# Squares on ScalarE with the second tile's tanh moved up, and the last channels of keys and values side by side in the projection

**Profile.** One profiled execution on the slowest core, in us unless ns is written; L12 is line 12 of the kernel. 1 busy time (PEld: TensorE's weight loads), 2 busy tenths in 40 slices (PEclk: granted clock), 3 DMA queues, 4 the chain that ended last, 5 costly groups with the idle time before them and its releaser, 6 DMA issues.

```text
span 530.3 us, 6885 instructions
## 1 busy us (share of the span) xinstructions
PE 433.3 (82%) x2435; PEld 322.3 (61%) x2435; DVE 423.2 (80%) x837; ACT 230.3 (43%) x333; POOL 290.8 (55%) x282
## 2 busy tenths in 40 slices
PE   5899997688788878788568559998989898989943
PEld 5654544466566656566437437858676867775912
DVE  5777955899999998988257756888989899899653
ACT  0256664533333434331132264456555555465522
POOL 2233511979898888894402434264847484646051
PEclk9999998779888979889759978999999998999975
DMA  8600000000000000000120001000000000100000
GB/s 334 190 0 1 0 2 1 0 0 1 1 0 1 1 0 0 1 0 0 48 110 1 1 0 31 2 7 1 31 1 32 1 30 2 32 0 31 1 30 30
DMA packets 10609, 12.66 MB, mean 24 GB/s; under 512 B 720, under 2 KB 9296, under 8 KB 10576
## 3 DMA queue, kind: packets, MB, share of 16 engines
q1 hardware_dynamic: 9712, 9.77, 5.7%
q10 hardware_dynamic: 864, 2.47, 1.2%
HBM read 8.99 MB, written 3.24 MB: 23 GB/s over the span
## 4 chain that ended last, share of the span: by engine, by line
PE 51%; DVE 29%; issue 10%; ACT 5%; POOL 4%; DMA 1%; ACTq 0%; POOLq 0%; DVEq 0%
PE psum L1137 14%; PE psum L1203 10%; PE psum L1277 7%; DVE arena L778 5%; PE psum L1194 5%; PE psum L1195 4%; DVE arena L804 3%; DVE arena L859 2%; DVE z L601 2%; PE psum L1131 2%; POOL rs L472 1%; PE psum L1281 1%; DVE hid L789 1%; DVE psum L703 1%; DVE arena L715 1%
## 5 line engine op out<-in xcount | busy, mean ns | idle before, releaser
L1277 PE MATMUL psum<-vf_w,arena 128*128 128x192 f32 x396 | 72.9, 335 | 11.8 <-DVE arena L783 9.8
L1277 PEld LDWEIGHTS psum<-vf_w,arena 128*128 128x128 f32 x396 | 65.7, 194 | 15.0 <-DVE arena L783 11.1
L1203 PE MATMUL psum<-arena,id 128*128 128x272 f32 (+1 forms) x240 | 61.3, 405 | 7.7 <-DVE arena L709 7.7
L1194 PE MATMUL psum<-k_all,id 128*128 128x272 f32 (+1 forms) x96 | 39.3, 500 | 29.7 <-DVE arena L715 25.9
L1203 PEld LDWEIGHTS psum<-arena,id 128*128 128x128 f32 x240 | 47.9, 201 | 17.4 <-DVE arena L709 8.5
L1059 ACT ACTIVATE arena<-psum,col,scale 128x512 f32<-128x512 f32 (+1 forms) x54 | 35.9, 745 | 37.6 <-PE psum L1306 37.2
L1048 ACT ACTIVATE arena<-psum,bias 128x512 f32<-128x512 f32 (+1 forms) x54 | 34.9, 652 | 32.9 <-PE psum L1137 32.9
L1194 PEld LDWEIGHTS psum<-k_all,id 128*128 128x128 f32 x96 | 22.8, 248 | 38.3 <-issue 33.8
L470 POOL TENSOR_SCALAR rs<-mv 128x4 f32<-128x4 f32 (+1 forms) x9 | 2.7, 304 | 74.3 <-DVE mv L797 74.3
L778 DVE TENSOR_TENSOR arena<-arena 128x512 f32<-128x512 f32 (+1 forms) x36 | 38.4, 1103 | 1.5 <-ACT arena L1048 1.4
L420 POOL TENSOR_TENSOR arena<-arena 128x1056 f32<-128x1056 f32 x12 | 23.4, 1948 | 27.8 <-DVE psum L674 27.8
(11 more groups left out here) (177 smaller groups left out, 1123.4 us busy)
## 6 DMA issues: line engine op xcount, KB each, us to landing
hid<-txt SPq DMA_DIRECT2D x8, 384.0 KB, 3.7
out<-hid SPq DMA_DIRECT2D x8, 384.0 KB, 2.6
arena<-kf_src ACTq DMA_DIRECT2D x1, 768.0 KB, 7.0
arena<-w SPq DMA_DIRECT2D x1, 768.0 KB, 6.8
arena<-rows SPq DMA_DIRECT2D x1, 672.0 KB, 5.8
arena<-attn_w ACTq DMA_DIRECT2D x1, 576.0 KB, 4.6
vf_w<-vf_src ACTq DMA_DIRECT2D x1, 576.0 KB, 9.4
arena<-tok_w SPq DMA_DIRECT2D x1, 576.0 KB, 11.2
```

The lines of the kernel that those rows point to most:

```text
L1194: pe.matmul(gain[par][:, cols], id32[:], slot(k_all, j)[:, at:at + n], start=True, stop=False)
L1203: mm = pe.matmul(gain[par][:, cols], id32[:], part, start=i == 0, stop=i == 2)
L1277: pe.matmul(ps[:, 0:C], kf[:, g, cols], vf_w[:, g], start=g == 0, stop=g == G - 1)
```

**Old kernel.**

- median of 3 runs: 530.6 us (529.87 to 532.18)
- profiled execution, its time and its span: 532.1 us, 530.3 us
- TensorE (PE) busy: 433.3 us, 82%
- VectorE (DVE) busy: 423.2 us, 80%
- ScalarE (ACT) busy: 230.3 us, 43%
- GpSimd (POOL) busy: 290.8 us, 55%
- squares on VectorE, L778: 36, 38.4 us busy, mean 1103 ns
- 390 to 420 us: TensorE, VectorE, ScalarE busy of 30 us: 26.71, 27.11, 15.53 us
- granted TensorE clock, 300:330 and 360:390: 0.83, 1.00

**Reference program.**

```python
def _ln(x, w, b): ...                     # layer norm over the channels
# attention block
h = _ln(x, ln1_w, ln1_b)
k = h @ Wk_a.T                            # 192 x 192 each
v = h @ Wv_a.T
sr = jax.nn.sigmoid(h @ Wr_a.T)
y = bi_wkv(decay / Tn, first / Tn, k, v)  # scans along the tokens, both ways
x = x + sr * y @ Wo_a.T
h = _ln(x, ln2_w, ln2_b)
kf = jnp.square(jax.nn.relu(h @ Wk_f.T))  # 192 -> 768
x = x + jax.nn.sigmoid(h @ Wr_f.T) * (kf @ Wv_f.T)
# quantized MLP
xq = _quant_act(x0, alpha_a1)
x1 = jnp.einsum('bsd,hd->bsh', xq, wq1)   # 192 -> 768
x1 = jax.nn.gelu(x1 * alpha_w1 * alpha_a1.mean() + b1, approximate=False)
hq = _quant_act(jnp.clip(x1, -10.0, 10.0), alpha_a2)
x2 = jnp.einsum('bsh,dh->bsd', hq, wq2) * alpha_w2 * alpha_a2.mean() + b2
```

**Change tried.** In the last stage the four squares of VectorE (groups 0, 1, 3 and 4; 2 and 5 stay with GpSimd) become activations of ScalarE with the function Square, behind its relus. ScalarE makes the tanh of the second tile ahead of the high half of z, and the second half pair of the hidden values ahead of that tanh; VectorE's order is changed to suit. In the projection one product with 128 weight columns, the last 64 of the keys and the last 64 of the values, takes the place of two with 64 columns each; an even sample has bank 5, an odd one bank 6. Each pair's last channels are stored by two instructions of 64 partitions for the keys and two for the values, in place of one of 128 each.

```diff
+ACT_SQUARES = (0, 1, 3, 4)
...
 # VectorE, projection
-                    dve.wait_ge(vb_done, pair + 1)
-                    V.tensor_scalar(v_all[:, bass.ds(pair + B, 1), IMG:T].rearrange("p a t -> p (a t)"), bank[6][:],
-                                    1 / WSCALE, bias[:, 4:5], ALU.mult, ALU.add).then_inc(v_stored, 1)
+                    dve.wait_ge(kvb_done, pair * 2 + 2)
+                    for half in (0, CB):
+                        V.tensor_scalar(slot(v_all, pair + B)[half:half + CB, IMG:T], bank[6 if half else 5][CB:P],
+                                        1 / WSCALE, bias[CB:P, 4:5], ALU.mult, ALU.add).then_inc(v_stored, 1)
...
 # VectorE, last stage
-            def squares(s, groups):
-                for g in groups:
-                    dve.wait_ge(kf_relu, s.n * G + g + 1)
-                    V.tensor_tensor(kf[:, g, 0:s.nw], kf[:, g, 0:s.nw], kf[:, g, 0:s.nw], ALU.mult).then_inc(kf_ready, 1)
...
-                if now:
-                    squares(now, mine[:2])
...
-                if now:
-                    squares(now, mine[2:])
...
                     round_hidden(last, 0)
+                    round_hidden(last, 1)
 
                 for q in range(QT):
                     if now and q < now.nt:
                         gate(now, q)
                     if last and q == 0:
-                        round_hidden(last, 1)
                         scale_hidden(last, 2)
                     if last and q == 1:
                         round_hidden(last, 2)
+                    if then and q == 1:
+                        low_half(then, halves2, hi2_ready, lo2_ready)
...
                     if then and q == 0:
                         normalize2(then)
-                    if then and q == 1:
-                        low_half(then, halves2, hi2_ready, lo2_ready)
...
 # ScalarE, projection
-                    hold(act, kb_done, pair + 1)
-                    store(slot(k_all, pair + B)[:, IMG:T], bank[5][:], ACT.Identity, 3, k_stored)
+                    act.wait_ge(kvb_done, pair * 2 + 2)
+                    for half in (0, CB):
+                        store(slot(k_all, pair + B)[half:half + CB, IMG:T], bank[6 if half else 5][0:CB], ACT.Identity, 3, k_stored)
...
 # ScalarE, last stage
+            def squares(s):
+                for g in ACT_SQUARES:
+                    act.wait_ge(kf_relu, s.n * G + g + 1)
+                    A.activation(kf[:, g, 0:s.nw], kf[:, g, 0:s.nw], ACT.Square).then_inc(kf_ready, 1)
...
                 if now:
                     relus(now)
+                    squares(now)
                 if last:
                     gelus(last)
                 for q in range(QT):
                     if now and q < now.nt:
                         gate(now, q)
-                    if last and q < G // 2:
-                        hidden(last, q)
-                    if then and q == 0:
+                    if last and q == 0:
+                        hidden(last, 0)
+                        hidden(last, 1)
+                    if then and q == 1:
                         high_half(then, halves2, z2_ready, z2_turned, hi2_ready)
+                    if last and q == 2:
+                        hidden(last, 2)
...
 # TensorE, projection, a step that is not the image's
-                            mm = group(bank[5 + j][now.half:now.half + CB], kvr_w, wcols, zt, slice(0, now.nw))
...
+                        if now.par == 0 and p:
+                            pe.wait_ge(k_stored, p * 4)
+                            pe.wait_ge(v_stored, p * 4)
+                            pe.wait_ge(r_stored, p * 3)
+                        group(bank[5 + now.par], kvr_w, slice(GB, GB + 2 * CB), zt, slice(0, now.nw)).then_inc(kvb_done, 1)
...
+                        group(bank[7][now.half:now.half + CB], kvr_w, wcols[2], zt, slice(0, now.nw)).then_inc(projected, 1)
```

More of the change, by code:

```diff
@@ L212, in fusion_kernel @@
         inv_spread, inv_copied = sem("inv_spread"), sem("inv_copied")
-        ka_done, va_done, ra_done, kb_done, vb_done, projected = (
-            sem(n) for n in ("ka_done", "va_done", "ra_done", "kb_done", "vb_done", "projected"))
+        ka_done, va_done, ra_done, kb_done, vb_done, kvb_done, projected = (
+            sem(n) for n in ("ka_done", "va_done", "ra_done", "kb_done", "vb_done", "kvb_done", "projected"))
         k_stored, v_stored, r_stored = sem("k_stored"), sem("v_stored"), sem("r_stored")
@@ L447, in wkv_round @@
                     divide(j - 1)
-            pool.wait_ge(k_stored, 2 + B + PAIRS)
-            pool.wait_ge(v_stored, 2 + B + PAIRS)
+            pool.wait_ge(k_stored, 2 + 2 * B)
+            pool.wait_ge(v_stored, 2 + 2 * B)
             arguments(0, 0)
@@ L638, in projection_round @@
                         V.tensor_scalar(img_slots(v_all), img_cols(bank[3][:, 0:P]), 1 / WSCALE, bias[:, 1:2], ALU.mult, ALU.add).then_inc(v_stored, 1)
-                        dve.wait_ge(vb_done, PAIRS + 1)
+                        dve.wait_ge(vb_done, 1)
                         V.tensor_scalar(img_b(v_all), bank[6][:, 0:64].rearrange("p (g t) -> p g t", g=PAIRS),
@@ L651, in _ @@
             dve.wait_ge(mlp_split, 4)
-            dve.wait_ge(k_stored, 2 + B + PAIRS)
+            dve.wait_ge(k_stored, 2 + 2 * B)
             dve.wait_ge(r_stored, 2 + B + PAIRS)
-            dve.wait_ge(v_stored, 2 + B + PAIRS)
+            dve.wait_ge(v_stored, 2 + 2 * B)
             for buf, val in ((env[0], NEG), (env[1], NEG), (sbk[0], 0.0), (sbk[1], 0.0), (gain[0], 0.0), (gain[1], 0.0)):
@@ L873, in round_of @@
             def round_of(now, last, then, before):
-                mine = [g for g in range(G) if g not in POOL_SQUARES]
                 first = not (now or last)
@@ L890, in round_of @@
                     prepare_ffn_2()
-                if now:
-                    squares(now, mine[2:])
-                if now and not last:
                     prepare_scales()
@@ L950, in store @@
                 scale = 1 / WSCALE if func == ACT.Identity else 0.5 / WSCALE
-                A.activation(dst, src, func, bias=bias[:, column:column + 1], scale=scale).then_inc(semaphore, 1)
+                A.activation(dst, src, func, bias=bias[0:src.shape[0], column:column + 1], scale=scale).then_inc(semaphore, 1)
             def split_mlp_weights(i):
@@ L993, in projection_round @@
                 if now and now.image:
-                    act.wait_ge(kb_done, PAIRS + 1)
+                    act.wait_ge(kb_done, 1)
                     store(img_b(k_all), bank[5][:, 0:64].rearrange("p (g t) -> p g t", g=PAIRS), ACT.Identity, 3, k_stored)
@@ L1031, in wkv_round @@
                     gains(j + 1, 1 - par)
-            act.wait_ge(k_stored, 2 + B + PAIRS)
+            act.wait_ge(k_stored, 2 + 2 * B)
             act.wait_ge(projected, 1 + B)
@@ L1140, in project_a @@
             def project_a(s, j, stored, done):
+                of_pair = 3 if j == 2 else 4
                 if s.image:
-                    pe.wait_ge(stored, 3 * PAIRS - 1)
+                    pe.wait_ge(stored, of_pair * (PAIRS - 1) + 2)
                 elif s.par:
-                    pe.wait_ge(stored, s.pair * 3 + 1)
-                elif not (isinstance(s.pair, int) and s.pair == 0):
-                    pe.wait_ge(stored, s.pair * 3 - 1)
+                    pe.wait_ge(stored, s.pair * of_pair + 1)
+                elif s.pair:
+                    pe.wait_ge(stored, (s.pair - 1) * of_pair + 2)
                 group(bank[2 + j][:, 0:s.nw], kvr_w, slice(j * CA, (j + 1) * CA), proj_z16[s.par], slice(0, s.nw)).then_inc(done, 1)
@@ L1165, in projection_round @@
                     zt, p = proj_z16[now.par], now.pair
[L1166 to L1177, removed]
-                            mm = group(bank[5 + j][now.half:now.half + CB], kvr_w, wcols, zt, slice(0, now.nw))
-                            if now.par or j == 2:
-                                mm.then_inc(done, 1)
+                    wcols = [slice(GB + j * CB, GB + (j + 1) * CB) for j in range(3)]
+                    if now.image:
+                        pe.wait_ge(k_stored, 4 * PAIRS)
+                        pe.wait_ge(v_stored, 4 * PAIRS)
+                        pe.wait_ge(r_stored, 3 * PAIRS)
+                        for j, done in enumerate((kb_done, vb_done, projected)):
+                            group(bank[5 + j][0:CB, 0:64], kvr_w, wcols[j], zt, slice(0, 64))
+                            group(bank[5 + j][CB:P, 0:64], kvr_w, wcols[j], zt, slice(64, 128)).then_inc(done, 1)
+                    else:
+                        if now.par == 0 and p:
[3 more added lines that the diff above has]
+                        group(bank[5 + now.par], kvr_w, slice(GB, GB + 2 * CB), zt, slice(0, now.nw)).then_inc(kvb_done, 1)
+                        if now.n == 0:
+                            pe.wait_ge(img_copied, 1)
+                            pe.wait_ge(bias_copied, 2)
```

(5 more changed lines are left out.)

**Outcome.** Change in run time: -3.5%.

The changed kernel takes 512.6 us (median of 4 runs, 511.31 to 513.86) against 530.8 us before (median of 4): a ratio of 0.9653, 95% interval 0.9625 to 0.9681, 18.2 us less. The profiled execution has a span of 511.4 us, against 530.3 us. 511 us was predicted.

What follows compares the result with a forecast made beforehand. TensorE was taken to set the pace in the projection and the end of the last stage, with VectorE close behind. 530.6 - 7 (projection) - 13 (last stage, 10 and 3) = about 511 us, between 503 and 518.

Steps and rivals of the forecast that it cites:

- 7 us in the projection: Projection: five matmuls fewer a round, 8.5 us over eight rounds, counted as 7 us because VectorE comes close.
- 10 us in the full rounds of the last stage: Last stage, full rounds: six TensorE waits ahead of the fourth tile, 9.8 us, go; some 10 us won.
- 3 us in its first rounds: Last stage, first rounds: 3 us go, where VectorE is on the chain with its preparation of weights.
- That the gaps would close: Last stage: with the second tile's tanh moved up and VectorE ahead, TensorE's 2.24 us gap before its fourth tile should close.
- That VectorE, without its squares, would be about 4 us ahead: Last stage: VectorE loses four squares of 1.1 us or more and gets about 4 us ahead.
- ScalarE's room for the squares: Last stage: four squares of about 0.6 us, 2.4 us, fit ScalarE's 2.91 us wait ahead of the gelus.
- VectorE's average load: Projection: VectorE takes about 6.55 us a round on average, against 6.3 us for TensorE.
- The double stores of half the partitions: Projection: two half stores add twice 0.74 us in every second round to VectorE's round of about 5.8 us.
- The forecast's way to the other side: Last stage: TensorE's clock falls from 1.00 to 0.83, 150 us grow by 30, end near 540 us; slower had 0.03.

**Why the prediction was right, and which of its terms were off.**

The prediction was 511 us, as 530.6 less 7 us in the projection, 10 us in the full rounds of the last stage and 3 us in its first rounds. 512.6 us was measured. The mechanism of the last stage was right, that one gap a round goes with the new order. That the sum came out so near is luck: the projection gave 1.7 us less than forecast, the full rounds 2.9 us more, the first rounds 3.2 us less.

- **The main cause of the gain.** Of 18.2 us the full rounds of the last stage gave 12.9, the five matmuls less in each round of the projection 5.3. TensorE sets the pace in the full rounds, and stood idle once a round ahead of its fourth tile, 9.8 us in six waits, because ScalarE's stream has the second tile's tanh behind the high half of z, which waits for VectorE. Moving the high half behind the tanh, and nothing else, took 8.1 us off the kernel (522.5 against 530.5 us), and left 3.2 us of the gaps; the whole new order alone took 11.0 us and left 1.8 us of them. The Trainium skill says that ScalarE and VectorE take their instructions strictly in order (Perfetto Trace Analysis, section Tensor Engine Instruction); the trace agrees: ScalarE was idle for 3.24 us up to 392.52 us, where the high half began, and the tanh ran behind it at 393.27, though TensorE had made its input by 389.32 us:

```profile
389.07 0.25 PE L1282 MATMUL psum<-rf_bias,pick 128*128 128x192 f16 x1
```

- **That the gaps would close: right.** With both changes no wait ahead of the fourth tile is left, and TensorE is busy for 25.00 of 25 us in a round, where it was for 24.76 of 27.
- **That VectorE, without its squares, would be about 4 us ahead: wrong.** With the squares alone moved, z was ready in five of the six rounds 19.3 us behind the round's first product, where it had been 19.6 to 20.4 us, so 0.3 to 1.1 us earlier (in the sixth not at all); beside the new order the move brings 0.5 to 1.5 us. VectorE then waits for TensorE itself, in one round 1.69 us for the transposes and 1.97 us for the attention product. The squares on ScalarE alone won 2.4 us (528.65 us, interval of the ratio 0.9932 to 0.9971) and left 6.1 of the 9.8 us of gaps. They are worth something beside the new order, since VectorE then reaches the second gate in time.
- **ScalarE's room for the squares: right.** Four take 2.17 us (2.4 forecast), inside the 2.91 us ahead of the gelus, and 0.83 us stay idle there.
- **The full rounds, 10 us: too small, 12.9 us measured.** To 9.8 us of waits come about 0.24 us each for the start again (a round without a gap takes 24.69 us, one with a gap of 2.24 us 27.17 us), and one group of matmuls at a low clock in the kernel before: 3.90 us in place of 2.22 behind a gap of 2.24 us. 9.8 + 1.4 + 1.7 = 12.9 us. These are figures of one profiled execution each; the group at the low clock need not come in every one.
- **The first rounds, 3 us: wrong, -0.2 us measured.** VectorE did get ahead there: its preparation of weights ended 8.0 us behind the first product of the stage, in place of 13.5 us. But TensorE's first tile of the round now waits 2.04 us for ScalarE's squares, which all stand behind the last relu, where it waited 1.46 us for GpSimd's, and its first group then takes 3.81 us in place of 2.22 at a lower granted clock (0.66 over 277 to 282 us, against 1.00 over 283 to 286 us before):

```profile
283.39 2.22 PE L1277 MATMUL psum<-vf_w,arena 128*128 128x192 f32 x12 [1.46 <-POOL arena L489]
```

```profile
277.52 3.81 PE L1283 MATMUL psum<-vf_w,arena 128*128 128x192 f32 x12 [2.04 <-ACT arena L1045]
```

  In the next round the up product, 12 matmuls, takes 5.1 us at a granted clock of 0.50, in place of 4.05 us at 0.63. With the squares alone on ScalarE the wait of 2.04 us and a first group of 3.80 us came too. As this part differs by 2 us between executions of the same code, -0.2 us says only that nothing like 3 us was won.
- **The projection, 7 us: too large, 5.3 us measured** (5.2 us with the projection's change alone). Five matmuls less make 1.08 us a round, as forecast, 8.6 us in eight. The forecast took off 1.5 us for VectorE's average load, 6.55 us a round; two rounds without the long tiles of x took it 12.8 us (39.65 to 52.48), 6.4 us each, against 6.29 us of TensorE. TensorE's waits for the low half, 2.4 us, and small delays besides took off 3.3 us. The average missed one thing: in the round of sample 4 GpSimd's subtraction of weights runs beside VectorE's four tiles of x, which take 3.89 us in place of 1.25. Before, VectorE had the slack for it (3.90 us there too, 56.65 to 60.55 us, with no wait of TensorE behind it). With the projection's change alone and the subtraction left out the tiles take 1.25 us, the wait of 1.64 us is gone and the projection is 1.8 us shorter (one run, 524.1 against 525.9 us). The Trainium skill says that VectorE and GpSimd share a pair of SBUF ports as an exclusive lock, which a tensor_scalar can hold or wait for (SBUF — State Buffer, section Who interferes with whom). That fits these two numbers; no run shows the port itself.
- **The double stores of half the partitions.** A store of 64 partitions takes as long as one of 128 (two take 1.54 us, one 0.75), as forecast. But the two take the place of one, so VectorE has 0.79 us more in every second round, 0.4 us on average. The forecast put both, 0.74 us on average, on a round of 5.8 us that seems to hold the old store already: a round without a pair's store took 5.45 us (31.39 to 36.84 us before). Putting the value stores behind the low half did not shorten the projection (47.01 against 46.74 us, one run).
- **The forecast's way to the other side**, a falling clock with TensorE busy without a break, did not come: the granted clock is 1.00 through the full rounds of the profiled execution.
- **The scans**, 0.8 us shorter without being touched, were in no term. That is within what executions differ by: the stretch with the scans takes 184.4 to 187.0 us in four kernels that have the same code up to its end. What makes it differ is open.

**What to carry to other kernels.**

When TensorE waits at one place of a round, look in the stream of the engine that releases it for what stands ahead of the releasing instruction: here one activation moved behind another was worth 8.1 us, and four operations taken off an engine busy for over 90% of the time 2.4 us. An engine's average load says little of how far ahead it will get once it is freed; it gets as far as the next thing that it waits for. And when an engine loses its slack, look for the round in which a neighbour makes one of its operations longer (here from 1.25 to 3.90 us), which cost nothing as long as the slack was there.

**What the runs showed of the hardware.**

- A gap can cost more than its length. In the kernel before and in three of its variants two gaps of about 2.24 us each came; behind one of the two the 12 matmuls took 3.90 us in place of 2.22, with a granted clock of 0.57 of 2.4 GHz, so mostly at the 1.2 GHz level. None of the gaps of 1.71 us or less ahead of the fourth tile had it. Behind the gap of 2.04 us in the first round of the last stage, in the changed kernel and with the squares alone moved, the group took 3.81 and 3.80 us. The kernel before, that group:

```profile
447.83 3.90 PE L1277 MATMUL psum<-vf_w,arena 128*128 128x192 f32 x12 [2.24 <-DVE arena L783]
```

  and windows before and behind its gap (window, its length, busy us of PE, PEld, DVE, ACT and POOL, granted clock, DMA share, GB/s):

```profile
442.00:445.60 3.60, 3.59 (x28) 3.23 (x26) 3.60 (x6) 1.06 (x1) 3.60 (x5) 1.00 0.01 2
447.80:451.80 4.00, 3.97 (x15) 3.90 (x16) 2.90 (x8) 1.73 (x3) 0.00 (x0) 0.57 0.00 0
```

  The Trainium skill tells of a kernel in which TensorE waits about 3 to 5 us for each slice from DMA and the products behind each wait start at the low clock (TensorE: Matmul & The Clock Gate, section HAM oscillation). Here the same came behind shorter gaps, of 2.24 us in one case of two.
- A 128x512 f32 square on VectorE took 0.69 us where GpSimd was idle (sample 0's round of the kernel before), 1.04 us beside GpSimd's additions (two in 2.07 us) and 1.46 us beside GpSimd's squares (two in 2.92 us). On ScalarE four in a row, begun beside GpSimd's squares, took 2.17 us, about 0.54 us each.
